# Output projection in sixteen-bit parts on a mix that is summed and normalised first, and another order at the passage to the plain steps

**Profiler page.** How to read it: one execution, slowest core, us unless ns; L and a number is a source line. 1 busy time by engine, 2 the same in 40 slices (tenths; PEclk the granted TensorE clock), 3 DMA queues, 4 the chain that set the end, 5 groups by cost and what they waited for, 6 DMA issues and landing times.

```text
span 542.1 us, 26675 instructions; the slowest of 8 cores (539.9 to 542.1 us)
## 1 busy us (share of the span) xinstructions
PE 495.7 (91%) x11046; PEld 436.6 (81%) x11046; DVE 445.9 (82%) x1676; ACT 361.0 (67%) x974; POOL 339.8 (63%) x409
## 2 busy tenths in 40 slices
PE   0598967899999999999999999999988999999993
PEld 0365545788988988898898898889987999999992
DVE  2896488799899989989989998999956887777775
ACT  0799648777777777777777777777774555555552
POOL 4365679989988988998998898899881000000000
PEclk9999979999999999999999999999999999999997
DMA  5930000000000000000000000000000221111111
GB/s 118 220 103 2 1 1 2 2 4 4 3 4 4 3 4 4 3 4 3 4 4 4 2 5 3 4 5 2 4 4 12 55 50 33 33 32 33 33 33 32
DMA packets 11919, 11.89 MB, mean 22 GB/s; under 512 B 2000, under 2 KB 11796, under 8 KB 11796
## 3 DMA queue, kind: packets, MB, share of 16 engines
q1 hardware_dynamic: 11358, 10.07, 7.9%
q10 hardware_dynamic: 438, 0.08, 0.1%
HBM read 5.95 MB, written 4.19 MB: 19 GB/s over the span
## 4 chain that ended last, share of the span: by engine, by line
PE 77%; POOL 6%; DVE 5%; ACT 5%; issue 4%; DMA 1%; SPq 0%; DVEq 0%; POOLq 0%; ACTq 0%
PE bank L1255 11%; PE bank L1240 10%; PE bank L1233 10%; PE bank L1168 9%; PE bank L1155 9%; PE bank L1309 6%; PE bank L1179 5%; PE bank L1187 4%; POOL probs_lo L420 3%; PE bank L1337 3%; PE bank L1202 2%; PE bank L1096 2%; DMA bias_rows<-in_L_conv_bq_dram 1%; PE bank L1208 1%; ACT g_n L929 1%
## 5 line engine op out<-in xcount | busy, mean ns | idle before, releaser
L420 POOL TENSOR_TENSOR probs_lo<-probs 128x512 f16<-128x512 f32 x256 | 262.7, 1052 | 27.6 <-ACT probs L958 15.9
L558 DVE TENSOR_REDUCE chunk_max<-bank 128x1 f32<-128x512 f32 x256 | 173.6, 680 | 8.6 <-PE bank L1155 7.6
L958 ACT ACTIVATE probs<-bank 128x512 f32<-128x512 f32 x256 | 151.5, 594 | 7.6 <-PE bank L1168 6.1
L1168 PE MATMUL bank<-queries,keys 128*128 128x128 f16 x1024 | 99.5, 220 | 1.1 <-ACT queries L952 0.8
L1155 PE MATMUL bank<-keys,queries 128*128 128x512 f16 x256 | 98.4, 385 | 2.0 <-DVE chunk_max L558 2.0
L1255 PE MATMUL bank<-l_hi,U_hi 128*128 128x64 f16 x696 | 79.2, 193 | 0.0
L1255 PE MATMUL bank<-l_lo,U_hi 128*128 128x64 f16 x696 | 79.2, 193 | 0.0
L1255 PE MATMUL bank<-l_hi,U_lo 128*128 128x64 f16 x696 | 79.2, 193 | 0.0
L1255 PEld LDWEIGHTS bank<-l_lo,U_hi 128*128 128x128 f16 x696 | 62.6, 98 | 19.8
L1179 PE MATMUL bank<-vals,probs 128*128 128x66 f16 x1024 | 74.7, 195 | 1.8 <-ACT mix_q L962 1.8
L1255 PEld LDWEIGHTS bank<-l_hi,U_hi 128*128 128x128 f16 x696 | 64.5, 98 | 0.8
(11 more groups left out here) (219 smaller groups left out, 1433.3 us busy)
## 6 DMA issues: line engine op xcount, KB each, us to landing
x_all<-in_x_dram SPq DMA_DIRECT2D x16, 256.0 KB, 7.4
out_dram<-y_out SPq DMA_DIRECT2D x64, 64.0 KB, 2.1
V_raw<-in_L_ffn_V_i_dram SPq DMA_DIRECT2D x1, 256.0 KB
U_raw<-in_L_ffn_U_i_dram SPq DMA_DIRECT2D x1, 256.0 KB
V_raw<-in_L_ffn_V_c_dram SPq DMA_DIRECT2D x1, 256.0 KB
U_raw<-in_L_ffn_U_c_dram SPq DMA_DIRECT2D x1, 256.0 KB
V_raw<-in_L_ffn_V_o_dram SPq DMA_DIRECT2D x1, 256.0 KB
U_raw<-in_L_ffn_U_o_dram SPq DMA_DIRECT2D x1, 256.0 KB
```

What stands on the lines that cost most here:

```text
L420: pool.tensor_tensor(probs_lo[:, k % PARTS, :], probs[:, k % FULL, :], probs_top[:, k % FULL, :], ALU.subtract).then_inc(low_done, 1)
L558: V.tensor_reduce(chunk_max[:, c:c + 1], peak_bank(u, c)[:, :], AX.X, ALU.max).then_inc(peak_read, 1)
L958: A.activation(probs[:, k % FULL, :], score_ps[k % 2][:, :], ACT.Exp, bias=LN_SHIFT, scale=score_scale).then_inc(exp_done, 1)
L1168: last = E.matmul(score_ps[c % 2][:, j * P:(j + 1) * P], keys[:, c * CH + j * P:c * CH + (j + 1) * P], queries[:, u * P:(u + 1) * P], star ...
```

**Timings so far.**

- time, median of 3 runs: 543.69 us (543.64 to 544.54)
- the profiled execution: 543.94 us, span of its slowest core 542.1 us
- spans of the 8 cores: 539.9 to 542.1 us
- TensorE busy: 495.7 us (91%), 11046 matmuls
- VectorE busy: 445.9 us (82%), 1676 instructions
- ScalarE busy: 361.0 us (67%), 974 instructions
- GpSimd busy: 339.8 us (63%), 409 instructions
- the chain that ended last: PE 77%, POOL 6%, DVE 5%, ACT 5%

**Reference program.**

```python
n = layer_norm(x, eps=1e-6)                       # over channels
q, k, v = relu(n @ Wq + bq), relu(n @ Wk + bk), relu(n @ Wv + bv)   # 256 -> 32
out = softmax(q @ k.T) @ v                        # 4096 x 32
x = x + relu(out @ Wo + bo)                       # 32 -> 256
# group norm and such of the file are not called; the second part is a recurrence over the 4096 tokens
t = layer_norm(x, eps=1e-5)
i, g, o = sigmoid(t_n @ U_i + b_i + h @ V_i), tanh(... U_c, b_c, V_c), sigmoid(... U_o, b_o, V_o)
c = h * c + i * g                                 # the state h stands where a forget gate would
h = o * tanh(c)                                   # h is the output of the step
return x + h
```

**Modification.** The three partial results in the bank of the mix are no longer projected in 32 bits. VectorE adds the two halves of the mix and the row sums into a free part of the bank (mix_sum), takes the reciprocal of the sum; ScalarE writes the normalised mix rounded to sixteen bits, twice (copy_mix), and VectorE the remainder (mix_rest). The three parts of 32 columns are turned in one sixteen-bit transpose and multiplied with Wo in three sixteen-bit parts (98 rows with the bias, 256 columns). Wo is scaled and split once, in the first two tiles (out_peaks, out_factors, out_weights, out_low). The row sum's division after the projection goes. At the passage the last two chunks of the mix, the gate inputs of the first plain steps, and the turning of tile 30's tokens change places; tile 31 uses bank score_ps[1] instead of misc; steps in halves begin at KEPT + 2 instead of KEPT + 4, and outputs at KEPT + 4 instead of KEPT + 2.

```diff
-    FREE = KEPT + 4
-    FIRST_OUT = KEPT + 2
+    FREE = KEPT + 2
+    FIRST_OUT = KEPT + 4
...
-    WHEN = {'copy_mix': 2, 'turn_mix': 3, 'copy_turned': 4, 'project': 4, 'row_sums': 4, 'attended': 5, 'stats': 6, 'roots': 7, 'norm': 9, 'turn_tokens': 10, 'high': 11, 'low': 10, 'turn_max': 6, 'row': 6, 'added': 5, 'root': 7, 'shifted': 7}
+    WHEN = {'copy_mix': 2, 'turn_mix': 3, 'copy_turned': 4, 'project': 4, 'mix_sum': 1, 'mix_rest': 1, 'attended': 5, 'stats': 6, 'roots': 7, 'norm': 9, 'turn_tokens': 10, 'high': 11, 'low': 10, 'turn_max': 6, 'row': 6, 'added': 5, 'root': 7, 'shifted': 7}
...
-        mix_q, mix_t = sb("mix_q", [P, 2 * VW]), sb("mix_t", [2 * VW, P])
+        mix_q, mix_t = sb("mix_q", [P, 3, D], h16), sb("mix_t", [QR, P], h16)
+        mix_sums = mix_ps[:, 2 * VW:3 * VW]
...
+        def token_bank(a):
+
+            return score_ps[1] if a == TILES - 1 else misc
...
-            for r in range(2):
-                sp.dma_start(Wo_x[r * VW:r * VW + D, 1:C + 1], Wo).then_inc(wo_loaded, 16)
-            sp.dma_start(Wo_x[D:VW, 1:C + 1], bo.rearrange("(a n) -> a n", a=1)).then_inc(wo_loaded, 16)
+            for r in range(3):
+                sp.dma_start(Wo_raw[r * D:(r + 1) * D, :], Wo).then_inc(wo_loaded, 16)
+            for r in range(QK, QR):
+                sp.dma_start(Wo_raw[r:r + 1, :], bo.rearrange("(a n) -> a n", a=1)).then_inc(wo_loaded, 16)
...
-            def scale_out_bias():
-                dve.wait_ge(wo_loaded, 3 * 16)
-                V.tensor_scalar(Wo_x[D:VW, 1:C + 1], Wo_x[D:VW, 1:C + 1], qkv_by[D:VW, 2:3], None, ALU.mult).then_inc(wo_ready, 1)
+            bias_and_low = slice(2 * D, QK + 1)
+
+            def out_peaks():
+                dve.wait_ge(wo_loaded, 5 * 16)
+                dve.wait_ge(ident_ready, 4)
+                link(V.tensor_scalar(Wo_raw[QK:QR, :], Wo_raw[QK:QR, :], qkv_by[QK:QR, 2:3], 1.0 / ONE, ALU.mult, ALU.mult))
+                V.tensor_reduce(l_peaks[bias_and_low, 3:4], Wo_raw[bias_and_low, :], AX.X, ALU.max, apply_absolute_value=True)
+
+            def out_factors():
+                link(V.tensor_scalar(out_pow[:, :].bitcast(i32), out_top[:, :].bitcast(i32), 0x7F800000, None, ALU.bitwise_and))
+                link(V.reciprocal(out_up[:, :], out_pow[:, :]))
+                V.tensor_scalar(out_by[:, :], out_pow[:, :], pow2[:, 3:4], 2.0 ** -23, ALU.mult, ALU.mult)
+                V.tensor_scalar(out_up[:, :], out_up[:, :], 2.0 ** 12, None, ALU.mult).then_inc(out_scaled, 1)
+
+            def out_low():
+                dve.wait_ge(out_high, 1)
+                V.scalar_tensor_tensor(Wo_16[bias_and_low, :], Wo_raw[bias_and_low, :], out_up[bias_and_low, :], Wo_16[bias_and_low, :],
+                                       ALU.mult, ALU.subtract).then_inc(wo_ready, 1)
...
+                if (u, c) == (0, 7):
+                    out_factors()
+                if (u, c) == (1, 1):
+                    out_low()
...
-            def row_sums(a):
-                dve.wait_ge(projected, a + 1)
-                V.reciprocal(rsum[:, :], misc[:, 0:1]).then_inc(rsum_ready, 1)
+            def mix_sum(a):
+                dve.wait_ge(mixed_chunk, CHUNKS * (a + 1))
+                V.tensor_reduce(mix_sums, mix_ps[:, 0:2 * VW].rearrange("p (r v) -> p v r", r=2), AX.X, ALU.add).then_inc(mix_summed, 1)
+                dve.wait_ge(mix_summed, a + 1)
+                V.reciprocal(rsum[:, :], mix_sums[:, D:VW]).then_inc(rsum_ready, 1)
+
+            def mix_rest(a):
+                dve.wait_ge(rsum_ready, a + 1)
+                dve.wait_ge(mix_split, a + 1)
+                V.scalar_tensor_tensor(mix_q[:, 1, :], mix_sums[:, 0:D], rsum[:, :], mix_q[:, 0, :], ALU.mult, ALU.subtract).then_inc(mix_copied, 1)
...
+                for a in token_at("mix_rest", u, c):
+                    mix_rest(a)
...
+            mix_sum(TILES - 1)
             kept_low(KEPT - 1)
-            token_low(TILES - 2)
+            mix_rest(TILES - 1)
...
-                    row_sums(TILES - 1)
                     attended_added(TILES - 1)
+                    token_low(TILES - 2)
...
             def copy_mix(a):
-                act.wait_ge(mixed_chunk, CHUNKS * (a + 1))
-                A.activation(mix_q[:, :], mix_ps[:, 0:2 * VW], ACT.Copy).then_inc(mix_copied, 1)
+                act.wait_ge(rsum_ready, a + 1)
+                wait(act, mix_turned, a)
+                A.activation(mix_q[:, 0::2, :], mix_sums[:, 0:D].unsqueeze(1).broadcast_to((P, 2, D)), ACT.Copy, scale=rsum[:, :]).then_inc(mix_split, 1)
+
+            def out_weights():
+                act.wait_ge(out_scaled, 1)
+                A.activation(Wo_16[:, :], Wo_raw[:, :], ACT.Copy, scale=out_up[0:QR, :]).then_inc(out_high, 1)
 
             def copy_turned(a):
                 act.wait_ge(mix_turned, a + 1)
-                A.activation(mix_t[:, :], misc[0:2 * VW, 0:P], ACT.Copy).then_inc(mix_ready, 1)
+                A.activation(mix_t[0:QK, :], token_bank(a)[:, :].bitcast(h16)[0:QK, 0:P], ACT.Copy).then_inc(mix_ready, 1)
 
             def attended_scaled(a):
-                act.wait_ge(rsum_ready, a + 1)
+                act.wait_ge(projected, a + 1)
                 wait(act, t_ready, a)
-                A.activation(attn[:, :], misc[:, 1:C + 1], ACT.Relu, scale=rsum[:, :]).then_inc(attended, 1)
+                A.activation(attn[:, :], token_bank(a)[:, 0:C], ACT.Relu, scale=out_by[:, :]).then_inc(attended, 1)
...
+                if (u, c) == (1, 0):
+                    out_weights()
...
+            copy_mix(TILES - 1)
+            copy_turned(TILES - 1)
             token_norm(TILES - 2)
-            token_high(TILES - 2)
-            copy_mix(TILES - 1)
             for n in range(KEPT, STEPS):
                 pair = ((0, first, n + 1), (1, second, n - FREE + 1)) if n >= FREE else ()
                 if n < FREE:
                     gates(first, n, n // PER % 2)
                 for k, sig, count in pair:
                     gates_half(k, sig, n, count)
-                if n == KEPT:
-                    copy_turned(TILES - 1)
...
+                    token_high(TILES - 2)
...
             def turn_mix(a):
                 pe.wait_ge(mix_copied, a + 1)
-                misc_free(mix_ready, a + 1)
-                E.transpose(misc[0:2 * VW, 0:P], mix_q[:, :], ident[:, :]).then_inc(mix_turned, 1)
+                if a == TILES - 1:
+                    pe.wait_ge(exp_done, CHUNKS * TILES)
+                else:
+                    misc_free(mix_ready, a + 1)
+                E.transpose(token_bank(a)[:, :].bitcast(h16)[0:QK, 0:P], mix_q[:, :, :].rearrange("p r d -> p (r d)"), ident_16[:, :]).then_inc(mix_turned, 1)
 
             def project_out(a):
                 pe.wait_ge(mix_ready, a + 1)
-                misc_free(attended, a + 1)
+                if a < TILES - 1:
+                    misc_free(attended, a + 1)
                 if a == 0:
-                    pe.wait_ge(wo_loaded, 3 * 16)
-                    pe.wait_ge(wo_ready, 2)
-                E.matmul(misc[:, 0:C + 1], mix_t[:, :], Wo_x[:, :], start=True, stop=True).then_inc(projected, 1)
+                    pe.wait_ge(const_ready, 1)
+                    pe.wait_ge(wo_ready, 1)
+                E.matmul(token_bank(a)[:, 0:C], mix_t[:, :], Wo_16[:, :], start=True, stop=True).then_inc(projected, 1)
 
             def turn_tokens(a):
                 pe.wait_ge(l_normed, a + 1)
-                misc_free(l_lo_done, a + 1)
+                if a == TILES - 1:
+                    pe.wait_ge(attended, a + 1)
+                else:
+                    misc_free(l_lo_done, a + 1)
                 for c in range(KC):
-                    last = E.transpose(misc[:, c * P:(c + 1) * P], l_n[:, c * P:(c + 1) * P], ident[:, :])
+                    last = E.transpose(token_bank(a)[:, c * P:(c + 1) * P], l_n[:, c * P:(c + 1) * P], ident[:, :])
...
+                if n == 1:
+                    pe.wait_ge(l_lo_done, TILES)
...
-                if (u, c) == (TILES - 1, CHUNKS - 1):
-                    inputs_ig(KEPT // PER)
...
-            turn_tokens(TILES - 2)
-            for c in range(CHUNKS - HIGH_LAG, CHUNKS):
-                mix_high(TILES - 1, c)
-            for c in range(CHUNKS - MIX_LAG, CHUNKS):
-                mix_low(TILES - 1, c)
-            inputs_o(KEPT // PER)
+            mix_high(TILES - 1, CHUNKS - 2)
+            mix_low(TILES - 1, CHUNKS - 2)
+            mix_high(TILES - 1, CHUNKS - 1)
+            inputs_ig(KEPT // PER, range(0, 10))
+            mix_low(TILES - 1, CHUNKS - 1)
+            inputs_ig(KEPT // PER, range(10, IG))
+            turn_mix(TILES - 1)
             for n in range(KEPT, STEPS):
                 t = n // PER
                 more = t + 1 < STEPS // PER
@@ -1454,18 +1503,23 @@
                 else:
                     state_products(first, n, t % 2, state_top(n - 1))
                 if n == KEPT:
-                    turn_mix(TILES - 1)
-                if n == FREE:
```

(52 more changed lines are left out.)

**Effect.** Slower: a run takes 3.2% more time than it did.

The changed kernel takes 561.62 us (560.86 to 579.18), against 543.66 us for the kernel before on the same chip: ratio 1.0322, interval 1.0308 to 1.0336, so 3.2% slower. The span of the profiled execution is 560.1 us.

A forecast was written before the change was run, and what follows sets the result against it. The prediction took TensorE, practically never idle, to bound the tile loop, with VectorE becoming the new limit in part. Its terms summed as 543.7 - 5 - 3.5 + 0.7 = 535.9; predicted 536.0 us, range 529.5 to 542.0.

The forecast's parts named there:

- VectorE becomes the new limit in part; 0.16 us a tile are left: Tile loop: VectorE's new reduction and subtraction, about 0.5 us against 0.7 us slack, leave 0.16 of 0.39 us a tile.
- its term for the loop: Over the 32 query tiles, 0.16 us a tile left of the 0.39: 5 us won in all.
- 0.39 us a tile leave TensorE: In each tile TensorE saves 0.33 us at the projection and about 0.06 at the transpose, 12 us at most.
- 3.5 us back at the passage: Last tile to plain steps: reordering against TensorE's waits (tokens 1.6, state 1.7 us) and earlier halved steps win 3.5 us.
- The scaling of the output weights costs 0.7 us: In the first two tiles, the added scaling of the output weights costs about 0.7 us.
- The way to the other side: Tile loop: mix bank's later release delays next mix or peaks 0.7 us a tile; about 550 us; chance of slower 0.10.

**Why the prediction was wrong.**

The prediction was 536.0 us, 8 us faster; the kernel took 561.6 us, 18 us slower. Of the 18.0 us between the two profiled spans 15.0 are lost in the loop over the tiles and 4.3 ahead of it, and 1.3 are won behind it. Point by point:

**The main cause.** In each tile VectorE adds the attention to x, 128x256 in 32 bits, both inputs in SBUF. The change does not touch this add, yet its mean went from 454 to 1008 ns, 17.7 us over the kernel. It now arrives while GpSimd is inside one of its instructions of 1.05 us and finishes only behind that instruction's end. VectorE has no slack there, the low part of the recurrent state (h_lo) stands behind the add, and TensorE waits for it 0.7 to 0.85 us in each tile. With the add replaced by an op with one SBUF input of the same size (it leaves out the addition), and all else as changed, the op took 0.42 us and the kernel 543.0 us. In the kernel before, with the add issued a little later and nothing added, the add met GpSimd, took 1014 ns, and the kernel took 555.1 us.

The traces give the length exactly. Where the add starts inside a GpSimd instruction, it ends 0.28 us behind that instruction's end, in 31 of 32 tiles of each of four kernels; the 32nd meets none:

| kernel | left of the GpSimd instruction at the add's start, us | the add, us |
|---|---|---|
| changed | 0.74 | 1.02 |
| before, add behind h_lo | 0.82 | 1.10 |
| before, ScalarE's wait gone | 0.43 | 0.71 |
| changed, add behind h_lo | 0.35 | 0.63 |

These are the tiles of the middle. Outside any GpSimd instruction it takes 0.42 us.

The Trainium skill states this on the page "SBUF — State Buffer", section "Who interferes with whom": VectorE instructions with two SBUF inputs contend with GpSimd instructions that read SBUF, as the second input comes through a read interface that both share, and "Issue order, not op shape, decides who blocks." By that rule the add is unharmed in a gap of GpSimd and held for the rest of an instruction otherwise; the traces agree, with 0.42 us in a gap, 1.02 us behind a running instruction, and 0.42 us for the one-input bn_stats beside running ones.

**Why the change brought them together.** Before, ScalarE's relu of the projection waited 0.57 us a tile for VectorE's reciprocal of the row sum. That looked like waste. But it delayed the next exponential, so GpSimd ran dry for 0.49 us just when the add came. The change divides earlier and the wait goes; GpSimd's gap, 0.58 us, then lies 1.3 us ahead of the add, and the add starts inside an instruction. With the wait put back into the changed kernel by an otherwise useless VectorE op, the add took 439 ns and the kernel 546.3 us. The reverse, taking the wait out of the kernel before, gave 558.8 us with the add at 717 ns. A gap of 0.48 us stayed there, but the add came 0.43 us ahead of it. Of the 0.53 us that a tile grew, the longer add has 0.30, and the dividing, one VectorE op more, 0.20. So in both kernels it is the moment at which the add starts that changed, and not always GpSimd's gap.

**"VectorE becomes the new limit in part; 0.16 us a tile are left."** This is the step that failed. The sizes were near: the new ops took 226 and 249 ns, and 0.44 us of added work in the kernel before cost nothing (543.9 us). What was missing is that the length of an existing op depends on when it runs. The prediction took all existing durations as fixed, so its term for the loop, 5 us won, came out as 15.0 us lost. Even with the add short, the loop gained only 1.1 us (294.4 for 295.5, with the add put behind h_lo) or 2.1 us (293.4, with the one-input op), and not 5. VectorE is then busy 95 to 97 us in 100. With the one-input op TensorE still stood 0.29 us a tile longer than before at the products that wait for h_lo. That VectorE's fill is the reason was not tried by itself.

**"0.39 us a tile leave TensorE."** This held. From the start of the projection's first matmul to the start of what follows it were 0.45 us before and are 0.12 us now:

```profile
254.16 0.62 PE L1202 MATMUL bank<-Wo_x,mix_t 66*128 66x257 f32 x2
254.61 0.19 PE L1255 MATMUL bank<-l_hi,U_hi 128*128 128x64 f16 x1
...
255.06 0.27 PE L1247 MATMUL bank<-Wo,mix_t 98*128 98x256 f16 x1
255.18 0.19 PE L1303 MATMUL bank<-l_hi,U_hi 128*128 128x64 f16 x1
```

The transpose went from 0.12 to 0.07 us in the same way, so 0.38 us in all. But added up from start to start over 14 tiles between 200 and 360 us, TensorE stands 0.90 us a tile longer at the products that wait for h_lo. 0.90 less 0.38 is 0.52 us, and a tile grew by 0.53 us, from 10.42 to 10.95. (TensorE's busy time, 492.3 for 495.7 us, does not show the saving, as matmuls overlap in it.)

**"3.5 us back at the passage."** From the recurrence's last gate activation inside the loop to the end it was 1.3 us (139.7 to 138.4). It was 2.3 us in the changed kernel with the add behind h_lo, 3.0 us with the one-input op and 1.4 us with ScalarE's wait put back. Right in kind, too large. TensorE's waits from 410 to 445 us in the changed kernel, where the kernel before, from 402 to 432 us, waited 1.7 us for the state and 1.6 us for the tokens:

```profile
PE bank L1340 <- DVE h_all L789: 0.6, 1, 0.6
PE bank L1357 <- DVE h_all L736: 0.5, 1, 0.5
PE bank L1238 <- DVE mix_q L672: 0.5, 1, 0.5
```

None of the waits that are left is over 0.6 us. Why not more was gained there was not tried.

**"The scaling of the output weights costs 0.7 us."** The start of the kernel up to the first gate activation of the recurrence became 4.3 us longer, and 3.7 to 5.0 us longer in three other kernels with the new mix. The waits from 66 to 106 us show more than the scaling itself. TensorE waits for the peaks of the gate weights, ahead of which VectorE now has two new ops of 0.71 and 0.42 us; that wait was 1.1 us before. And it waits for the first mix: VectorE waited 2.7 us for ScalarE's copy of it, while ScalarE was at work on gate weights and exponentials, from 85.5 to 88.9 us:

```profile
PE bank L1220 <- DVE mix_q L672: 3.9, 2, 2.9
DVE mix_q L672 <- ACT mix_q L998: 3.2, 2, 2.7
...
PE bank L1441 <- DVE l_peaks L528: 2.5, 1, 2.5
```

The granted clock from 70 to 110 us was 0.79 on average against 0.91 before, after stretches in which TensorE had run less. From 85 to 90 us, around the wait for the mix, its matmuls were busy 1.5 us (3.3 before), and from 90 to 95 us the granted clock was 0.66 of the full one (1.00 before). How the 4.3 us divide between the waits and the clock was not tried.

**The way to the other side.** It was put as the bank of the mix being held through four hand-overs, 0.7 us a tile, with a time near 550 us. The direction came true, the mechanism did not: from 200 to 400 us TensorE waited for the mix once, 0.7 us; the hand-overs cost only in the first tiles.

**What to carry to other kernels.**

Before removing work or a wait from a full pipeline, list the VectorE instructions that read two SBUF tensors and see where GpSimd stands when each starts; if one of them lives in a GpSimd gap, ask what makes that gap and what brings the op there at that moment. Here a small wait off the critical engine kept two engines apart, so that removing it was slower than keeping it. Such an add can be moved within its slot, and whether that helps has to be read from the new trace (the same move cost 11 us in one kernel and saved 16 us in the other). Work added to a nearly full engine cost nothing ahead of a wait that it already had (0.44 us a tile on VectorE, 543.9 us).

**What the runs showed of the hardware.**

- The time that VectorE's add is held is booked in its own duration (0.42 us becomes 1.02, up to 1.23 us) and not as a wait. The list of waits of the changed kernel has no line for it; only the mean of a group, or the same op's minimum and median (421 and 1024 ns), gives it away.
- GpSimd was hardly lengthened on average: its instruction took 1052 ns before and 1047 ns after. Single ones that started while the add was under way took longer than the usual 1.04 us: 1.14 us in the kernel before, up to 1.22 us where the add itself was being held.
- A copy of 128x128 in 32 bits from SBUF to SBUF on VectorE (warm_c, once a kernel) took 456 ns before and 954 ns in the changed kernel. It has one input, yet it ended 0.08 us behind the end of a GpSimd instruction in every one of the eight kernels, whether it took 295 or 1130 ns. So it looks held too; no run changed it by itself.
